# A decoder layer on one core: gate, tangent, mix, gate scaling and Bm product moved one or two steps later, key steps and one copy moved sooner

## The diff under test

The gate product (Wg) goes from step 10 to 12, its tangent on ScalarE from 11 to 13, the mix on VectorE from 13 to 14, the scaled gate from 14 to 15, and the Bm product from 13 to 14. The copy of the first half's value products on ScalarE goes from step 10 to 9. The five key steps on VectorE, which stood one to a step in 6 to 10, stand in 6, 7 (two of them), 8 and 9. No operation is added or taken away.

```diff
 # TensorE
-                    if step == 10 and s.active(GATE):
+                    if step == 12 and s.active(GATE):
                         pe.wait_ge(V("inp_ready"), s.count(GATE, 2, 2))
                         bank_free(pe, D0_ORDER, s, 2)
                         dense(dbank[0], WgT, inp, V("d_gate"))
...
-                    if s.active(GATE) and step == (7 if last else 13):
+                    if s.active(GATE) and step == (7 if last else 14):
...
 # ScalarE
-                    if step == 10 and s.active(SCORES):
+                    if step == 9 and s.active(SCORES):
                         pv_copy(s, SCORES, 0)
-                    if step == 11 and s.active(GATE):
+                    if step == 13 and s.active(GATE):
...
 # VectorE
-                    if step in (6, 7, 8, 9, 10) and s.active(QKV):
-                        k_step(s, step - 6)
+                    if s.active(QKV):
+                        for n in {6: (0,), 7: (1, 2), 8: (3,), 9: (4,)}.get(step, ()):
+                            k_step(s, n)
...
-                    if step == 13 and s.active(GATE):
+                    if step == 14 and s.active(GATE):
 
                         dve.wait_ge(V("th_ready"), s.count(GATE, 2, 2))
...
-                    if step == 14 and s.active(GATE):
+                    if step == 15 and s.active(GATE):
                         dve.tensor_scalar(gate[:, :, :, bass.ds(s.batch(GATE), 1)].rearrange("p k q a -> p k (q a)"),
```

## The computation

```python
# x, ctx: (32, 256, 256); D = 256, 16 heads of 16, one key/value head shared by all
x = x + attention(layernorm(x))                    # softmax over 256 keys, then @ wo + bo

def step(carry, xs):                               # second part, over the 256 rows of time
    r, state = carry
    qt, kt, vt = xs                                # qt from layernorm(x); kt = vt = ctx
    r = decay * r + kt * vt
    inp = (qt * r).reshape(B, D) @ Wi.T + bi
    gate = sigmoid(inp @ Wg.T + bg)
    blended = gate * state + (1.0 - gate) * inp
    state = tanh(blended @ A.T + inp @ Bm.T)
    return (r, state), state @ Wo.T + bo
x = x + scan(step, layernorm(x), ctx)
x = x + int8_linear(layernorm(x))                  # one scale over all of x
```

## Baseline

| | |
|---|---|
| median of 3 runs | 1291.07 us (1289.76 to 1293.17) |
| profiled execution | 1289.67 us, span 1287.9 us |
| TensorE matmul busy, whole span | 1183.4 us (92%) |
| VectorE busy | 948.4 us (74%) |
| ScalarE busy | 643.6 us (50%) |
| TensorE busy from 500 to 680 us, in the pipeline | 175.41 of 180 us |
| VectorE busy in the same stretch | 143.16 us |
| granted TensorE clock in that stretch | 1.00 |
| chain that ended last | TensorE 70%, DMA 12%, VectorE 10% |

### One profiled run, no edit

The page is one execution under the profiler, slowest core; times in us unless marked ns, Lnnn a source line. Parts: engine busy times, 40 slices in busy tenths (PEclk is TensorE's granted clock), DMA queues, the critical chain, the costliest instruction groups (busy, mean ns, idle before and its releaser), DMA issues.

```text
span 1287.9 us, 33055 instructions
## 1 busy us (share of the span) xinstructions
PE 1183.4 (92%) x12537; PEld 925.5 (72%) x12537; DVE 948.4 (74%) x3143; ACT 643.6 (50%) x1481; POOL 324.0 (25%) x497
## 2 busy tenths in 40 slices
PE   2767999999999999999999999886999999999978
PEld 1434666667667666666776676565899999999968
DVE  2765778877788687778878877743688878888878
ACT  1234556556556565656666666562333333333346
POOL 1212332233223232323322232223011111111161
PEclk7778999999999999999999999998999999999989
DMA  7364546655665466557547546235332111111115
GB/s 132 54 88 81 103 94 107 128 104 100 111 132 92 100 110 122 103 107 114 125 100 115 131 96 106 89 95 154 97 105 88 52 52 56 56 52 52 51 59 205
DMA packets 177554, 126.19 MB, mean 98 GB/s; under 512 B 15862, under 2 KB 173302, under 8 KB 177398
## 3 DMA queue, kind: packets, MB, share of 16 engines
q1 hardware_dynamic: 175408, 123.98, 45.4%
q10 hardware_dynamic: 1990, 0.12, 0.1%
HBM read 77.65 MB, written 46.14 MB: 96 GB/s over the span
## 4 chain that ended last, share of the span: by engine, by line
PE 70%; DMA 12%; DVE 10%; issue 3%; SPq 3%; POOL 1%; ACT 1%; ACTq 0%; DVEq 0%; POOLq 0%
PE bank L591 11%; PE bank L777 10%; PE bank L750 9%; PE bank L605 8%; DMA pool<-q_parts 8%; PE bank L640 6%; PE bank L628 5%; PE bank L728 4%; DMA q_parts<-late 4%; PE bank L583 4%; DVE late L1077 4%; PE bank L690 3%; SPq L479 2%; PE bank L670 2%; PE bank L737 2%
## 5 line engine op out<-in xcount | busy, mean ns | idle before, releaser
L1077 DVE TENSOR_REDUCE late<-bank 128x2 f32<-128x512 f32 x512 | 346.2, 684 | 196.8 <-PE bank L640 194.2
L834 ACT ACTIVATE pool<-bank 128x512 f32<-128x512 f32 x512 | 299.9, 602 | 301.4 <-PE bank L628 301.4
L640 PE MATMUL bank<-late,pool 96*128 96x256 bf16 x1024 | 201.5, 279 | 60.9 <-DMA pool<-q_parts 42.2
L640 PEld LDWEIGHTS bank<-late,pool 96*128 96x128 bf16 x1024 | 95.7, 99 | 158.9 <-DMA pool<-q_parts 56.3
L628 PE MATMUL bank<-pool,late 97*128 97x512 bf16 x512 | 196.1, 385 | 4.7 <-ACT pool L834 1.2
L834 ACT ACTIVATE xres<-bank 128x64 f32<-128x64 f32 x256 | 57.1, 223 | 218.5 <-PE bank L777 218.5
L331 POOL TENSOR_SCALAR ln<-ln 128x2 f32<-128x2 f32 x64 | 14.3, 223 | 466.7 <-DVE ln L1022 466.7
L605 PE MATMUL bank<-pool,late 128*32 128x256 f32 x2048 | 129.8, 396 | 1.0 <-ACT pool L834 1.0
L777 PE MATMUL bank<-uh,Apart 128*128 128x32 f16 x3072 | 117.9, 177 | 1.3 <-DVE uh L1180 1.0
L834 ACT ACTIVATE late<-bank 128x512 f32<-128x512 f32 (+1 forms) x192 | 101.4, 528 | 32.7 <-PE bank L583 16.2
L1180 DVE TENSOR_TENSOR uh<-attn,xres 128x64 f16<-128x64 f32 x256 | 57.8, 226 | 68.2 <-ACT xres L834 66.4
(11 more groups left out here) (128 smaller groups left out, 2261.6 us busy)
## 6 DMA issues: line engine op xcount, KB each, us to landing
pool<-q_parts SPq DMA_DIRECT2D x192, 128.0 KB, 5.0
q_parts<-late SPq DMA_DIRECT2D x32, 384.0 KB, 2.7
xin<-in_x_dram SPq DMA_DIRECT2D x32, 256.0 KB, 6.6
xres<-in_x_dram SPq DMA_DIRECT2D x32, 256.0 KB, 3.0
cin<-in_ctx_dram SPq DMA_DIRECT2D x32, 256.0 KB, 3.3
x_rows<-xres SPq DMA_DIRECT2D x32, 256.0 KB, 2.2
mix_parts<-mix SPq DMA_DIRECT2D x32, 256.0 KB, 2.6
drive_rows<-late SPq DMA_DIRECT2D x32, 256.0 KB, 3.4
```

Source lines behind the costliest of these rows:

```text
L640: ins = pe.matmul(mbank[step % 2][:, e * S:(e + 1) * S], qx[0:MROW, r, h + e, m * P:(m + 1) * P], kb[0:MROW, r, :], start=True, stop=True)
L834: act.activation(dst, src, func, **kw).then_inc(V(signal), 1)
L1077: dve.tensor_reduce(mx[:, s.ring(MAXES, 2), H * m + h:H * m + h + 2], mbank[step % 2][:, :].rearrange("p (e q) -> p e q", e=2), AX_X, ALU. ...
```

## Forecast, written ahead of the run

TensorE was taken to set the pace, losing time mainly between slots. About 7 us of reduction waits over 32 batches, less roughly a third to longer query waits, left 5 us gained: 1286 us, range 1275 to 1295 us.

## On the chip

The kernel now needs 0.61% less time.

The change makes the kernel faster: 1282.06 us median (1279.38 to 1286.15, 6 runs) against 1289.97 us (1288.38 to 1293.17, 6 runs) for the kernel before, a ratio of 0.9939 with a 95% interval of 0.9918 to 0.9959, or 7.9 us less. The profiled execution took 1279.38 us, against 1289.67 before.

The account below looks back on a forecast made before the run.

Parts of the forecast that it names:

- Where the time was lost: Between two slots, TensorE's first maxima product waits for the later of query parts (11.9 us) and step 14's reduction (4.3 us).
- What cures it: On VectorE, the 0.83 us mix moves behind the reduction of step 14, which then ends about 0.8 us sooner.
- The price of the seam: TensorE's waits for reductions between two slots: 4.3 us over 19 slots, about 7 us over the 32 batches.
- What the queries take back: At the slot boundary, roughly a third of about 7 us turns into longer waits for the queries; 5 us stay.
- the sum of 5 us: Predicted net gain over 32 batches: about 7 us of reduction waits, less roughly a third lost to the queries.
- The risk named: Steps 10 and 11 too short: TensorE waits 0.3 us at step 12 every slot, about 9 us, making 1300 us.

## Afterwards

### Why the prediction was right in direction and range, and wrong in the cause it gave

The prediction was 1286 us, faster, within 1275 to 1295; the kernel took 1282.06 us, against 1289.97 before.

**Where the time was lost: right, but for one part.** It said that TensorE loses time at the seam, where one slot of the pipeline goes over into the next, to the later of the loaded queries and the reduction of step 14. The changed kernel's slots, where the queries are in time, are 0.77 us shorter at best (23.71 us against 24.48), and the seam had lost 0.78 us by the starts of its products. A third of that was behind an exponential, which it had not named.

**What cures it: wrong.** It said that moving the mix behind the reduction of step 14 ends that reduction about 0.8 us sooner and frees the bank. With the mix and the scaled gate moved alone, the reduction started 0.42 us after the start of its products instead of 0.83, so 0.41 us sooner: it can't start before its products are there. The kernel then took 1292.04 us, ratio 0.9992 (0.9966 to 1.0017): no gain. With the whole change except these two the ratio was 0.9937, as with the change (0.9939). The main cause of the measured gain is the later place of the gate product, its tangent and the Bm product: moved alone, from step 10 to 12, 11 to 13 and 13 to 14, they gave 1285.31 us, ratio 0.9954 (0.9934 to 0.9974). How this works is read from the starts in the traces: a long product keeps TensorE busy for 1.7 us, in which the readers of both pairs of banks catch up (ScalarE's exponentials on the banks of the scores, VectorE's reductions on those of the maxima). With the Bm product at step 13 there was none in steps 14, 15 and the next step 0: their short products asked for banks every 0.44 us, faster than exponentials of 0.60 us and reductions of 0.68 us, with the mix and the gate between them, can free them. The Bm product moved alone only shifts the gap: TensorE then lost 0.62 us at step 14, behind an exponential that stood behind the tangent, and the time was 1289.61 us, ratio 0.9977.

The Trainium skill, in "PSUM — Partial Sum Buffer", section "Engine vs sequencer instructions", says that the queues of ScalarE, VectorE and GpSimd are strictly first in, first out, and that matmuls start and complete in program order. The trace agrees: in the seam of the kernel before, the turn of `xhat` started at 561.70 us though its input was written by about 547 us, since two products ahead of it had waited 0.78 us for banks.

**The price of the seam: too small.** It took 4.3 us in 19 slots, 0.23 us a slot, from the idle time that the list of waits gives. By the starts of the products an undisturbed seam lost 0.78 us: 0.50 for the reduction and 0.28 for an exponential on ScalarE, a part that the prediction did not have. The list counts less because a matmul shown as 0.38 us long starts 0.22 us ahead of the next one: of the gap of 0.50 us it shows 0.34, and of the 0.28 nothing.

**What the queries take back: too small.** It let them keep a third. In the slots where the store of the queries was quick (under 3.3 us) the median fell by 0.30 us (24.60 to 24.30) of the possible 0.78, and in those with a slow store by 0.14 (25.83 to 25.69). So more than half was taken back. The two errors in size pull opposite ways, so it is luck in part that the sum of 5 us came near the 7.9 measured. That the queries set the end is shown twice. With the key steps and the copy put back TensorE lost 0.55 us in every slot at the turn of the heads, and the kernel took 1282.57 us, no longer than with the change. With the queries stored 0.23 us sooner, by a change of order on VectorE alone, it took 1266.91 us, ratio 0.9813, though why it gained as much as that is open.

The Trainium skill, in "DMA: Bandwidth & Descriptors", section "Anatomy of one DMA — SWDGE (gpsimd) path", puts a fixed cost of about 2 us on a DMA, most of it the receipt of the last write. The path here is another one, issued by SyncE; the trace comes near it in size: from the issue of the queries' store to that of their load it took 2.8 us in a quick slot, the moving of 384 KB included. The loads behind it took 5.1 us from issue to landing in the median.

**The risk named: half right.** It feared that steps 10 and 11 become too short, with 0.3 us lost at step 12 and 1300 us. In the changed kernel no wait is there. Without the earlier copy there is one, of 0.55 us at step 11, and it costs nothing that was measured (1282.57 us), since the queries hide it. So the key steps and the copy, moved sooner, are worth nothing that these runs can measure.

### What to carry to other kernels

Where several short products in a row share two banks with slow readers, put the long products between them: find the stretch in which the readers are behind, and judge a move of one piece by where its wait turns up next. Read a loss at TensorE from the starts of its instructions, not from the idle time beside them. Before pricing a saved wait, find what would end that stretch next; here a chain through DRAM kept more than half of it, and shortening that chain by 0.23 us brought more than the whole change, for a reason only in part known.

### What the runs showed of the hardware that was not expected

TensorE's granted clock fell behind some of the long seams. The kernel before, two stretches behind one of them (busy time of each engine, clock, DMA share), and the wait that came first:

```profile
485.40:488.80 3.40, 3.40 (x25) 1.95 (x28) 1.92 (x4) 1.08 (x2) 0.00 (x0) 0.50 0.67 213
488.90:492.00 3.10, 3.10 (x35) 2.08 (x27) 1.99 (x6) 1.09 (x2) 0.00 (x0) 1.00 0.39 138
```

```profile
485.29 0.54 PE L640 MATMUL bank<-late,pool 96*128 96x256 bf16 x2 [2.01 <-DMA pool<-q_parts]
```

TensorE had waited 2.01 us for the queries, then ran at 0.50 (1.2 GHz) for 3.4 us and at 1.00 (2.4 GHz) again. The three such slots of the kernel before took 26.0 to 26.1 us, where 24.6 was usual. It happened in 3 of the 25 slots before, 2 after, 5 with VectorE's part alone (the mix and the scaled gate) and none with the Bm product alone, and so blurs comparisons of a few microseconds. The length of the wait doesn't decide it by itself: in the same execution of the kernel before, waits of 2.12 and 2.03 us for the queries (until 178.95 and 230.09 us) left the clock at 1.00, and after one of 1.51 us (until 280.36) it was 0.51 over the next 3.5 us. The Trainium skill, in "TensorE: Matmul & The Clock Gate", section "HAM oscillation — how this bites in real kernels", describes a kernel whose TensorE falls to the lower clock again each time it has waited for a DMA between groups of matmuls. The trace agrees in kind, as the wait of 2.01 us is one for a DMA, but not each time, as the waits of 2.12 and 2.03 us show.

The other surprise: the same store of the queries took 2.8 us in one slot and 4.0 to 4.7 in the next (from its issue to that of the load), in turn, from about 150 to 530 us, both before and after the change. What it collides with was not tried and stays open.
